# Roots ahead of row splits, one scaling moved into a wait, and weight loads released one expert sooner, in a decoder layer with routed experts

**Profiler page.** The page is one execution under the profiler, slowest core; times in us unless marked ns, Lnnn a source line. Parts: engine busy times, 40 slices in busy tenths (PEclk is TensorE's granted clock), DMA queues, the critical chain, the costliest instruction groups (busy, mean ns, idle before and its releaser), DMA issues.

```text
span 200.1 us, 3970 instructions
## 1 busy us (share of the span) xinstructions
PE 183.0 (91%) x1486; PEld 171.0 (85%) x1486; DVE 144.6 (72%) x301; ACT 117.2 (59%) x218; POOL 95.6 (48%) x111
## 2 busy tenths in 40 slices
PE   8799999998999999877999999799999999999910
PEld 8589997987678788777999999799999999999910
DVE  1678958988828788789799985898795959673200
ACT  2455976514854644442286876996977959592000
POOL 1676003773302365662257888824880736332460
PEclk9958999999999999999999999999999999999985
DMA  5999999768600514056010159999697634040422
GB/s 159 329 422 435 224 186 185 153 216 316 287 3 0 203 44 130 2 139 238 3 49 25 52 161 375 352 365 362 156 300 193 215 47 46 6 52 3 49 25 25
DMA packets 9534, 32.68 MB, mean 163 GB/s; under 512 B 1572, under 2 KB 5556, under 8 KB 7098
## 3 DMA queue, kind: packets, MB, share of 16 engines
q1 hardware_dynamic: 6224, 28.56, 44.0%
q0 software_dynamic: 2976, 3.69, 10.7%
q10 hardware_dynamic: 315, 0.17, 0.4%
HBM read 28.57 MB, written 3.85 MB: 162 GB/s over the span
## 4 chain that ended last, share of the span: by engine, by line
PE 73%; DVE 8%; DMA 5%; issue 4%; POOL 4%; ACT 3%; SPq 0%; DVEq 0%; POOLq 0%
PE bank L768 16%; PE bank L770 15%; PE bank L769 15%; PE bank L904 5%; PE bank L924 4%; PE bank L933 4%; DMA x_all<-in_x_dram 3%; PE bank L1010 2%; DMA out_dram<-y_sb,put_idx 2%; DVE xh L1226 2%; PE bank L761 2%; PE bank L1041 1%; POOL w_lo L440 1%; DVE gx L1225 1%; PE bank L959 1%
## 5 line engine op out<-in xcount | busy, mean ns | idle before, releaser
L495 POOL DMA_INDIRECT out_dram<-y_sb,put_idx x16 | 30.2, 1885 | 34.6 <-DMA out_dram<-y_sb,put_idx 18.8
L1131 DVE TENSOR_TENSOR w_lo<-raw,w_hi 128x2048 fp32r<-128x2048 f32 (+1 forms) x22 | 37.0, 1701 | 8.5 <-ACT w_hi L552 8.4
L552 ACT ACTIVATE w_hi<-raw 128x2048 fp32r<-128x2048 f32 (+1 forms) x22 | 31.1, 1443 | 11.7 <-PE bank L770 9.0
L768 PE MATMUL bank<-xeT_hi,w_hi 128*128 128x240 f32 x128 | 35.9, 280 | 1.2 <-issue 1.1
L770 PE MATMUL bank<-xeT_hi,w_lo 128*128 128x240 f32 x128 | 35.2, 275 | 0.0
L769 PE MATMUL bank<-xeT_lo,w_hi 128*128 128x240 f32 x128 | 35.2, 275 | 0.0
L768 PE MATMUL bank<-w_hi,hid_hi 128*120 128x256 f32 x120 | 33.7, 281 | 0.0
L770 PE MATMUL bank<-w_hi,hid_lo 128*120 128x256 f32 x120 | 33.7, 281 | 0.0
L769 PE MATMUL bank<-w_lo,hid_hi 128*120 128x256 f32 x120 | 33.6, 280 | 0.0
L711 ACT ACTIVATE hid<-bank,vec 128x240 f32<-128x240 f32 x64 | 24.7, 459 | 3.7 <-PE bank L770 3.4
L768 PEld LDWEIGHTS bank<-xeT_hi,w_hi 128*128 128x128 f32 x128 | 24.2, 189 | 1.6 <-issue 1.6
(11 more groups left out here) (211 smaller groups left out, 422.4 us busy)
## 6 DMA issues: line engine op xcount, KB each, us to landing
raw<-in_w_dram SPq DMA_DIRECT2D x16, 1024.0 KB, 7.5
yT<-in_y_turned_dram SPq DMA_DIRECT2D x1, 2896.0 KB, 17.3
yr<-in_y_rows_dram SPq DMA_DIRECT2D x1, 2200.7 KB
b_sb<-in_b_dram SPq DMA_DIRECT2D x1, 960.0 KB
wa<-in_w_att_dram SPq DMA_DIRECT2D x1, 899.0 KB, 9.4
out_dram<-x_all SPq DMA_DIRECT2D x2, 400.0 KB
xn_dram<-xn_all SPq DMA_DIRECT2D x2, 400.0 KB
wl<-in_w_lru_dram SPq DMA_DIRECT2D x3, 256.0 KB, 7.1
```

Of the source, the lines that this page charges most:

```text
L495: pool.indirect_dma_start(out, bass.IndirectOffsetOnAxis(ap=put_idx[:, h:h + 1], axis=0), y_sb[:, e % 2, j, :], None, bounds_check=OUT_ROW ...
L552: ins = act.activation(split_of(u)[0][:, cols], raw[u % RAW][:, cols], ACT.Copy)
L768: pe.matmul(dst, a[0], b[0], start=first, stop=False, **kw)
L1131: ins = dve.tensor_tensor(lo[:, cols], raw[u % RAW][:, cols], hi[:, cols].bitcast(F32), ALU.subtract)
```

**Timings so far.**

- median of 3 runs: 201.53 us (200.91 to 202.0)
- the profiled execution's own time: 201.88 us
- its span in the profile: 200.1 us
- granted TensorE clock, mean: 0.967 of full speed
- busy: TensorE matmul: 183.0 us (91%)
- busy: VectorE: 144.6 us (72%)
- busy: ScalarE: 117.2 us (59%)
- busy: GpSimd: 95.6 us (48%)
- DMA, HBM read: 28.57 MB

**Task.**

```python
x = x + _L0_attn_ref(_layernorm(x), ...)
x = x + _L0_xattn_ref(_layernorm(x), ctx_768, ...)
x = x + _L0_ffn_ref(_layernorm(x), ...)

def _L0_ffn_ref(x, Wg, bg, W1, b1, W2, b2):
    logits = xt @ Wg + bg
    probs = jax.nn.softmax(logits, axis=-1)
    gate_vals, exp_idx = jax.lax.top_k(probs, K)
    ...
    pos = jnp.sum((jnp.cumsum(oh, axis=0) - oh) * oh, axis=-1)
    ...
    buf = buf.at[eidx, pos_c].add(jnp.where(keep[:, None], xk, 0.0))
    h = jax.nn.gelu(jnp.einsum('ecd,edf->ecf', buf, W1) + b1[:, None, :], approximate=True)
    ye = jnp.einsum('ecf,efd->ecd', h, W2) + b2[:, None, :]
    ...
```

**Modification.** SyncE's load 6 and the loads after it wait for the rows of expert 2 in place of expert 3's. GpSimd takes the roots of batches 6 and 7 before its low splits of batches 4 to 7. VectorE scales batch 6 before it builds batch 7's residual, and scales batch 7 after the one-hot choice, where the gates' sum and reciprocal stood; these move behind the eight `hot0` comparisons. ScalarE makes the high part of batch 7's rows after the exponential. A wait for the root of batch 7 stands ahead of that batch's logits.

```diff
@@ sync
             raw_load(sp, RAW + 1)
-            sp.wait_ge(got[2], 32)
+            sp.wait_ge(got[1], 32)
             for u in range(RAW + 2, 2 * E):
                 raw_load(sp, u)
@@ gpsimd
             for b in range(B):
                 rstd_of(2, b)
                 if b >= 2 and b < B - 2:
                     split_rows(b - 2)
-                if b == B - 3:
-                    split_low(B - 4)
-                if b == B - 2:
-                    split_low(B - 3)
-            split_low(B - 2)
-            split_low(B - 1)
+            for b in range(B - 4, B):
+                split_low(b)
@@ scalar
             rows_high(B - 2)
-            act.wait_ge(xn_ready, 2 * B)
-            rows_high(B - 1)
...
             act.activation(e2[:, :], dlog[:, :], ACT.Exp).then_inc(e2_ready, 1)
+            act.wait_ge(xn_ready, 2 * B)
+            rows_high(B - 1)
@@ vector, logits_out
                 if b == B - 1:
+                    dve.wait_ge(rstd_ready, 3 * B)
@@ vector
+            ln_scale(2, B - 2)
             x3_evac(B - 1)
-            ln_scale(2, B - 2)
             logits_out(B - 3)
             best(B - 3)
             dve.wait_ge(pe_wsum, 1)
             link(dve.tensor_scalar(wsum[:, :], bank[6][0:S, 0:E], -1.0, None, ALU.mult))
-            ln_scale(2, B - 1)
...
                               ALU.is_equal).then_inc(hot_ready, 1)
-            dve.wait_ge(e2_ready, 1)
-            link(dve.tensor_scalar(den[:, :], e2[:, :], 1.0, None, ALU.add))
-            dve.reciprocal(gate[:, 0:B], den[:, :]).then_inc(gate0_ready, 1)
+            ln_scale(2, B - 1)
...
             for b in range(B):
                 dve.tensor_scalar(hot0[0:S, b, :], cst[0:S, C_ROW:C_ROW + CAP], row0[:, 0, b:b + 1], None,
                                   ALU.is_equal).then_inc(hot0_ready, 1)
+
+            dve.wait_ge(e2_ready, 1)
+            link(dve.tensor_scalar(den[:, :], e2[:, :], 1.0, None, ALU.add))
+            dve.reciprocal(gate[:, 0:B], den[:, :]).then_inc(gate0_ready, 1)
```

**Predicted.** A serial VectorE, GpSimd and TensorE chain was to bound about 84 to 97 us, TensorE 97 to 186 us. Front -0.3, gap -1.15 and stall +1.7 gave +0.25 us, about 201.8 us; range 200.0 to 203.5 us.

**Outcome.** The kernel now needs 1.4% more time.

The kernel became slower: 204.85 us as the median of 5 runs, against 202.0 us for the kernel before beside it; the ratio is 1.0139 (95% interval 1.0109 to 1.0169). A second set of runs gave 204.68 us against 201.8 us, ratio 1.0142 (1.0125 to 1.0159). Ratios here, and the times of the experiments, leave out disturbed executions, which took 3 to 4% longer: the 212.82 us of these five, in all nine of 27 of the kernels with the new front and one of 35 of those without it (why is not known).

A forecast was written before the change was run, and what follows sets the result against it.

The forecast's parts named there:

- The front: Batch 6, before TensorE's turns: root ahead of splits, scaling before batch 7's residual; 0.3 of 0.47 us idle gained.
- The earlier loads: Ahead of expert 3's first product: loads released 5.6 us sooner remove ScalarE's 2.69 us wait and TensorE's 1.15 us gap.
- The gather of expert 3: Before TensorE's turn of expert 3's rows: second gather beside weight loads lands late; stall 1.6 to 3.9 us, taken as 1.7.
- its worst case: At expert 3's rows: gather takes the full 9.1 us, 3.9 us of stall against 1.45 us gained, 204.0 us.

The follow-up runs named there:

- one load early: The changed kernel with only load 6 released after expert 2's rows, the later loads after expert 3's; 201.31 and 201.94 us, against 201.81 us before.

**Why the prediction was wrong.**

The forecast was 201.8 us, no change worth measuring; the kernel took 204.85 us, ratio 1.0139. The main cause is the one-line release of the weight loads by an expert sooner: that line alone, put into the kernel before, made the time 206.19 us (ratio 1.0233), and the changed kernel without it was level with the kernel before (0.9988, 0.9962 to 1.0014). Three loads of 1 MB then run beside the gather of expert 3's rows, which lands 8.4 us after its issue in place of 4.2 us, and TensorE stands idle for 3.06 us and then works at half clock for about 3 us.

- **The front (the new order of roots, scalings and splits) was to give 0.3 us.** Right in size: the trace has 0.33 us less from batch 6's residual to expert 0's first product, and that part alone can't be told from no change in the times. The way there was not quite as foretold. What held TensorE's turns of batch 6 back in the kernel before was not the late root as such (it ended at 85.42 us) but the scaling behind batch 7's residual on VectorE (from 85.72 us); with the root sooner this scaling could go first. Up to the choice of experts 0.80 us were gained (from the reciprocal of batch 6's residual, 8.09 us before, 7.29 us with the front alone), and 0.48 us were lost behind it, because VectorE's operation on the slots took 0.67 us in place of 0.19 us: it started 0.10 us after GpSimd's split of batch 7 and ended within 0.05 us of it. In the kernel before the same happened to batch 7's logits (0.64 us, started 0.12 us after the split of batch 7 and ended within 0.03 us of it; 0.23 us now). The Trainium skill, "SBUF — State Buffer", section "SBUF: two separate sides", states that a VectorE operation with two SBUF inputs and a GpSimd operation that reads SBUF exclude each other at a shared pair of ports; these two operations are of that kind, and their ends agree with it.
- **The earlier loads were to remove ScalarE's wait for expert 3's weights and TensorE's gap of 1.15 us ahead of that expert's first product.** Right: the gap vanished, and where the clock stayed full (one load early, or the wait filled with matmuls) the stretch from TensorE's turn (transpose) of expert 3's rows to that of expert 4's became 1.34 us shorter (11.51 against 12.85 us).
- **The gather of expert 3 was to land late and stall TensorE.** The mechanism was right, and the landing (8.4 us) lay inside the 6.8 to 9.1 us that were taken from other gathers beside loads. **The term was mis-sized:** out of a stall of 1.6 to 3.9 us the sum took 1.7 us, near the lower end, with the hope that the gather would get through before the loads filled the queues; the measured stall was 3.22 us (9.03 against 5.81 us between the turns of experts 2 and 3). The loads went out between 110.6 and 112.6 us and the gather at 111.63, so that it was in their midst. The range ended at 203.5 us, below the 204.0 us that the forecast itself gave for its worst case. With one load in place of three beside it the gather landed after 6.4 us and the stall was 1.02 us. The Trainium skill, "DMA: Bandwidth & Descriptors", section "Queues, rings and completion order", states that each DMA engine goes round the queues that have work, a packet at a time; the gather landed at 120.0 us, later than alone but ahead of the second and the third load (121.4 and 125.4 us), which agrees with that.
- **What happens behind the stall was not in the sum at all.** TensorE's granted clock fell from 1.00 to 0.50 (1.2 of 2.4 GHz) after the idle time, and that cost 1.62 us: filling the wait with matmuls that nobody reads kept it at 1.00 and shortened the next stretch from 13.13 to 11.50 us, with the rows just as late.

With the measured terms (front, gap, stall, clock) the sum is -0.33 - 1.34 + 3.22 + 1.62 = +3.17 us, against the 2.9 us of the times and the +0.25 us of the forecast. The last three are read off the intervals between the turns and add up to what these show; the 0.3 us between the sum and the times stays within what executions of one kernel differ by.

**What to carry to other kernels.**

A load that waits for something it has no data dependence on may be waiting so that a latency-bound transfer gets through: before it is released sooner, look at which small transfers would then share the DMA engines with it, and at who needs them next. Take the delay from rows of the same kernel where such transfers met, at its middle and not at its kind end. A stall of the engine that sets the time is to be priced with the clock that follows it: here 3.2 us of waiting cost 4.8 us.

**What the runs showed of the hardware.**

- The landing of one gather of 120 rows, from its issue: 4.2 us with no load beside it, 6.4 us with one load of 1 MB, 8.4 to 9.0 us with three in the four kernels that release them early; in the changed kernel the DMA engines moved 300 to 400 GB/s meanwhile.
- TensorE's clock didn't fall during the idle 3 us but after them: in the changed kernel 120 to 121 us still averages 0.70, and in the kernel before with the loads alone it stood at 1.00 until 122.5 us, 0.9 us after the work had begun again. After a wait of 1.02 us (one load early) it stayed at 1.00.
- Expert 0's path had a similar exchange between engines at the 0.1 us scale: moving GpSimd's split of batch 7 away from VectorE's logits (0.64 to 0.23 us) put it beside VectorE's slots (0.19 to 0.67 us), and the earlier splits made the difference of the two best logits slower (0.17 to 0.38 us, ending with the split of batch 6).
